# Storing and reloading a tile slot piece by piece in a fused Fourier and gradient kernel

### What does this kernel compute?

```python
def _L0_conv_ref(x, W):              # 32 x 32 low modes, mixed over channels
    xf = jnp.fft.rfft2(x, axes=(1, 2))
    low = xf[:, :modes, :modes, :]
    out_low = jnp.einsum('bxyc,xycd->bxyd', low, W.astype(xf.dtype))
    out_f = jnp.pad(out_low, ...)
    return jnp.fft.irfft2(out_f, s=(h, w), axes=(1, 2))
...
def _L1_conv_ref(x):                 # size of the Sobel gradient of the pooled image
    pooled = _avg_pool3_same(x)
    grad_x = _depthwise3(pooled, kx)
    grad_y = _depthwise3(pooled, ky)
    return jnp.sqrt(grad_x * grad_x + grad_y * grad_y + EPSILON)
...
x = x + _L0_conv_ref(_gn(x), L0_conv_W)
x = x + _L1_conv_ref(_gn(x))
```

### What was edited?

A tile's stores are no longer all waited for before its first load. Each column group has a semaphore for its stores, in place of one for each slot. SyncE issues the store of group 0, then that of group 1, waits for group 0's, issues group 0's two loads, then the store of group 2, waits for group 1's, and so on. The bytes, the number of transfers and the work of the other engines are the same. In the last turn, the loads of the strips are issued after all four stores of the tile have landed.

```diff
-        x_out = [sem(f"x_out{i}") for i in range(XSLOTS)]
+        x_out = [sem(f"x_out{i}") for i in range(PH)]
...
         def stores(n, k):
-            each = 16 * PH * (TILES // XSLOTS)
-            if k % XSLOTS == 0:
-                return n * (each + 16 * PH) + 16 * PH * (k // XSLOTS + 2)
-            return n * each + 16 * PH * (k // XSLOTS + 1)
+            return 16 * (n * (TILES + 1) + k + 2)
...
-                def load(n, k):
-                    for r in range(RB):
-                        row = (RB * k + r) * VALID
-                        for e in range(PH):
+                def load(n, k, columns=range(PH)):
+                    for e in columns:
+                        for r in range(RB):
+                            row = (RB * k + r) * VALID
                             sp.dma_start(xb[e * ROWS:(e + 1) * ROWS, k % XSLOTS, r, 1:1 + UP, :],
                                          x[n, row:row + ROWS, e, :].rearrange("h (u c) -> h u c", c=CH)
                                          ).then_inc(x_in[k % XSLOTS], 16)
...
-                def store(n, k):
+                def store(n, k, e):
                     slot, row = k % XSLOTS, RB * k * VALID + 2
-                    for e in range(PH):
-                        ...
+                    first = e * ROWS + 2
+                    dst = out[n, row:row + RB * VALID, e, :].rearrange("(r h) (u c) -> h r u c", r=RB, c=CH)
+                    if k == 0:
+                        sp.dma_start(out[n, 0:2, e, :].rearrange("h (u c) -> h u c", c=CH),
+                                     xb[e * ROWS:e * ROWS + 2, slot, 0, 1:1 + UP, :]).then_inc(x_out[e], 16)
+                    sp.dma_start(dst, xb[first:first + VALID, slot, :, 1:1 + UP, :]).then_inc(x_out[e], 16)
...
                         sp.wait_ge(out_done, n * STEPS + (k + 1) * HG)
-                        store(n, k)
+                        alone(sp, passed)
+                        after = k + XSLOTS
+                        for e in range(PH + 1):
+                            if e < PH:
+                                store(n, k, e)
+                            if e > 0:
+                                sp.wait_ge(x_out[e - 1], stores(n, k))
+                                alone(sp, passed)
+                                if not (last and after >= TILES):
+                                    load(n + after // TILES, after % TILES, range(e - 1, e))
                         if last and k in (0, TILES - 1):
                             load_strip_y(1 if k else 0)
-                        after = k + XSLOTS
-                        if last and after >= TILES + CG:
-                            continue
-                        sp.wait_ge(x_out[k % XSLOTS], stores(n, k))
-                        if last and after >= TILES:
+                        if last and TILES <= after < TILES + CG:
                             load_strip(after - TILES)
-                        else:
-                            load(n + after // TILES, after % TILES)
```

More of the change, by code:

```diff
@@ L846, in _ @@
                             sp.dma_start(out[cg * B + b, STRIP0 + 2:, e, :].rearrange("h (u c) -> h u c", c=CH),
-                                         xb[rows, cg, r, 1:1 + UP, :]).then_inc(x_out[cg], 16)
-                for slot in range(XSLOTS):
-                    sp.wait_ge(x_out[slot], stores(TURNS - 1, TILES - XSLOTS + slot) + (16 * B * PH if slot < CG else 0))
+                                         xb[rows, cg, r, 1:1 + UP, :]).then_inc(x_out[e], 16)
+                for e in range(PH):
+                    sp.wait_ge(x_out[e], stores(TURNS - 1, TILES - 1) + 16 * B * CG)
             @block.gpsimd
```

### What did one profiled run look like?

The page is one execution under the profiler, slowest core; times in us unless marked ns, Lnnn a source line. Parts: engine busy times, 40 slices in busy tenths (PEclk is TensorE's granted clock), DMA queues, the critical chain, the costliest instruction groups (busy, mean ns, idle before and its releaser), DMA issues.

```text
span 4693.4 us, 136611 instructions
## 1 busy us (share of the span) xinstructions
PE 4122.4 (88%) x48474; PEld 2563.2 (55%) x48474; DVE 3815.7 (81%) x5959; ACT 3137.7 (67%) x4490; POOL 549.0 (12%) x1025
## 2 busy tenths in 40 slices
PE   5899886369999989999998999899989998999984
PEld 2334333246666665656565666566656665666553
DVE  5999996558888878878887889788978897888874
ACT  1222223448887877877787878787878887887764
POOL 2000000011111111111111111111111111111000
PEclk9999997579999999999999999999999999999997
DMA  9999993077777767776766767677767776777764
GB/s 296 389 379 381 384 388 125 1 185 172 168 175 169 173 153 164 165 172 152 170 165 154 173 159 177 146 170 163 182 153 173 171 181 161 167 171 167 181 133 100
DMA packets 203101, 893.06 MB, mean 190 GB/s; under 512 B 53425, under 2 KB 53874, under 8 KB 130738
## 3 DMA queue, kind: packets, MB, share of 16 engines
q1 hardware_dynamic: 177202, 859.92, 68.3%
q0 software_dynamic: 25216, 24.37, 2.4%
HBM read 603.03 MB, written 281.09 MB: 188 GB/s over the span
## 4 chain that ended last, share of the span: by engine, by line
PE 69%; issue 6%; DMA 1%; SPq 1%; ACT 0%; DVE 0%; POOL 0%; POOLq 0%; ACTq 0%; DVEq 0%
PE gps L994 50%; PE yps L935 15%; PE mps L913 3%; PE mps L935 1%; DMA strip_y<-aside 0%; DMA g_t<-strip_y 0%; DMA out_dram<-xb 0%; SPq L808 0%; ACT aside L1062 0%; PE mps L968 0%; DMA xb<-x_dram 0%; SPq L833 0%; DMA first_modes<-mixed_modes 0%; SPq L778 0%; POOL stage L873 0%
## 5 line engine op out<-in xcount | busy, mean ns | idle before, releaser
L994 PE MATMUL gps<-phi,hmat 64*128 64x512 f32 (+1 forms) x10368 | 1636.9, 400 | 20.8 <-issue 15.3
L1088 ACT ACTIVATE sq<-gps 128x1024 f32<-128x1024 f32 x1168 | 1199.6, 1027 | 556.6 <-PE gps L994 556.5
L994 PE MATMUL gps<-plo,hmat 64*128 64x512 f32 (+1 forms) x10368 | 1519.6, 375 | 31.4 <-issue 31.3
L994 PEld LDWEIGHTS gps<-phi,hmat 64*128 64x128 f32 x10368 | 869.6, 189 | 559.1 <-issue 464.1
L994 PEld LDWEIGHTS gps<-plo,hmat 64*128 64x128 f32 x10368 | 962.7, 189 | 220.1 <-issue 43.9
L1149 DVE TENSOR_TENSOR xb<-xb,yps 128x520 f32<-128x520 f32 x1152 | 798.0, 693 | 310.6 <-PE yps L935 310.0
L1166 DVE TENSOR_TENSOR ssum<-sq 128x512 f32<-128x512 f32 x1168 | 808.7, 692 | 294.7 <-ACT sq L1088 222.0
L1098 ACT ACTIVATE mag<-ssum,eps_t,gscale 128x512 f32<-128x512 f32 x1152 | 939.2, 815 | 0.0
L1176 DVE SCALAR_TENSOR_TENSOR xb<-xb,mean,mag 128x516 f32<-128x516 f32 x1152 | 865.2, 751 | 23.6 <-issue 23.2
L935 PE MATMUL yps<-g_t,eh_t 64*32 64x260 f32 x18432 | 809.4, 398 | 81.5 <-issue 80.3
L1157 DVE TENSOR_TENSOR plo<-xb,phi 128x520 fp32r<-128x520 f32 x1168 | 811.6, 695 | 23.1 <-ACT phi L1080 0.6
(11 more groups left out here) (105 smaller groups left out, 1418.4 us busy)
## 6 DMA issues: line engine op xcount, KB each, us to landing
xb<-x_dram SPq DMA_DIRECT2D x1152, 256.0 KB, 6.0
xa<-x_dram SPq DMA_DIRECT2D x128, 2048.0 KB, 14.1
out_dram<-xb SPq DMA_DIRECT2D x576, 448.0 KB
raw<-mixed_modes POOLq DMA_DIRECT2D x484, 32.0 KB, 5.1
mixed_modes<-split SPq DMA_DIRECT2D x8, 1024.0 KB
strip_y<-aside POOLq DMA_DIRECT2D x256, 16.2 KB, 5.6
g_t<-strip_y SPq DMA_DIRECT2D x4, 1040.0 KB, 12.7
wt<-w_dram POOLq DMA_DIRECT2D x32, 128.0 KB, 12.0
```

The lines of the kernel that those rows point to most:

```text
L994: last = T.matmul(gps[s.two][:, d].rearrange("p (r v) -> p r v", r=RB)[:, blocks], hmat[rows, v, d, near], part[rows, s.three, blocks, u * ...
L1088: A.activation(sq[:, s.two], gps[s.two][:], ACT.Square).then_inc(sq_done, 1)
```

### How long did it take before?

| | |
|---|---|
| time, median of 3 | 4731.84 us (4731.21 to 4737.86) |
| the profiled execution's own time | 4694.97 us |
| its span | 4693.4 us |
| TensorE matmul busy | 4122.4 us, 88% |
| VectorE busy | 3815.7 us, 81% |
| ScalarE busy | 3137.7 us, 67% |
| mean granted clock of TensorE | 0.948 |
| HBM read and written | 603.03 MB and 281.09 MB |
| chain that ended last | PE 69%, issue 6%, DMA 1%, SPq 1% |

### What did the forecast say?

The prediction took TensorE to bound the kernel where the change acts, and only its "issue" losses to move the time: 4731.8 - 17 = 4715 us, with a range of 4665 to 4765 us.

### Did it help?

The edit saved 4.0% of the run time.

The changed kernel takes 4544.52 us, median of 4 runs (4544.00 to 4557.19), against 4734.85 us before (4731.21 to 4741.47, 4 runs). The ratio is 0.9603, with a 95% interval of 0.9582 to 0.9624: 190 us or 4.0% faster. The profiled executions show 151 us of it, 4542.6 us against 4693.4 us, because the profiled one of before was itself some 40 us quicker than its timed runs. What follows explains the spans.

A forecast was written before the change was run, and what follows sets the result against it.

The forecast's parts named there:

- earlier loads are worth nothing: Gradient pass: TensorE waited for the loaded tile only once, 0.4 us, so loads landing earlier gain nothing by themselves.
- the mechanism: TensorE's "issue" gaps, 171.3 us in 97 gaps, read as instruction fetches that stand behind data in the DMA engines.
- a shorter queue and a longer busy stretch nearly cancel: At the DMA engines, fetches meet a shorter queue but the busy stretch is longer without pause; small gain, 17 us.
- a tenth of 171.3 us: Estimated gain from TensorE's "issue" gaps: 17 us.
- The three rows of "issue": TensorE's "issue" losses before the change: 80.3 + 46.6 + 44.4 = 171.3 us in 97 gaps, 3.6% of the run.
- at most one column group's loads outstanding: In the DMA queue after the change: at most about two stores' and one column group's loads outstanding, against 2 MB of loads.
- The rival that was named: Mixed reads and writes keep DMA engines full, TensorE's gaps grow a fifth, 34 us, to 4766 us; slower: chance 0.26.

### Why was the prediction wrong?

**The main cause.** The time fell by 4.0% because TensorE's instructions come through the same DMA engines as the data, and the changed kernel no longer queues 2 MB of loads ahead of them. With the loads held to two column groups (1 MB) under way and all of them still behind the last store, the kernel took 4539.8 us against 4737.9 us beside it, ratio 0.9586 (0.9543 to 0.9629); the whole change has 0.9603 (0.9582 to 0.9624). With three groups (1.5 MB) under way, and the same finer semaphores and order of loads, it took 4669.7 us.

**Right: earlier loads are worth nothing.** The prediction said that TensorE waited for a loaded tile for 0.4 us in all, so that loads landing earlier gain nothing. With all loads still behind all stores, but both held to two groups under way, the kernel took 4532.0 us, no slower than with the early loads, though TensorE now waited 26.0 us for the loads of tiles (and 34.9 us for those of the strips at the end, where the changed kernel loses 37.5 us). With early loads behind stores that were issued all at once it took 4664.4 us, 1.5% faster only.

**Right, as far as the runs show it: the mechanism.** It read TensorE's "issue" gaps as instructions that stand behind data. The middle half of its gaps over 0.6 us ends 1.35 to 1.60 us behind the end of a packet of the instruction queue, the "issue" gaps stand a whole number of 256 TensorE instructions apart in 62 of 77 cases, and in the kernel before such packets start 0.26 times in a us in the pause between stores and loads, and 0.05 times in a us while the loads are queued. The Trainium skill, in Runtime: NRT & Kernel Launch, section "Instruction fetch mechanics", says that an engine's instructions are refilled in blocks of 16 KiB by a queue of the sequencer's own. The trace agrees, with 388 packets and 6.36 MB. It calls the cost of a block's boundary "mostly hidden", and there this case differs: "issue" gaps over 0.6 us came to 147 us between 1050 and 4400 us.

**Wrong: that a shorter queue and a longer busy stretch nearly cancel.** This is the step that failed. The prediction took a tenth of 171.3 us, 17 us, as a guess with no row behind it, and set against the shorter queue that the engines' busy stretch would be longer and have no pause. The three rows of "issue" fell from 171.3 to 95.2 us, by 44%, not by 10%. The two sides were far from equal: "issue" gaps that start 12 us or more after a tile's first store, from the load phase on, fell from 106 to 23 us, and those that start earlier rose from 42 to 59 us (34 and 48 us by a border 0.3 us away). The missing pause isn't shown to be what costs this, for with the pause kept and only the loads held back the early gaps rose too, to 63 us. Nor does it count how long the engines are busy: in that kernel the data queue's share of the engines rose from 68.3% to 71.2%, and the time fell as far as in the changed kernel, where the share was 64.0%. One reading was off as well: the prediction had at most one column group's loads outstanding, and the last two groups' four loads go out together.

**Missing: two further terms.** In the gradient pass TensorE's idle time fell by 92 us, of which those three rows are 76 us. Its waits for the operands that GpSimd prepares fell too, from 49.8 to 21.6 us, while the row with the waits for the strips rose from 21.4 to 37.5 us. And its busy time fell by 58 us. Part of that is clock: in the whole pass TensorE was busy for 254 us at the lower level, 1.2 GHz, before the change and for 172 us after it, and the mean granted clock from 1050 to 4400 us rose from 0.97 to 0.99. Low stretches go with gaps: 40 of the 41 from 1050 to 4500 us of the kernel before had a gap of 1.5 us or more in them or a few us ahead of them. The matmuls on `phi` took 643 ns each at the lower level and 394 ns at the upper one, so an estimate from these rows is that the clock gave back some 32 us, or 41 us if all work took twice as long there. The other 17 to 26 us of the 58 no row explains. 92 + 58 = 150 us, the whole difference of the spans, 4693.4 - 4542.6 = 151 us. So each us of idle time that went took 0.6 us of busy time with it, and the prediction counted the idle time alone. The timed runs differ by 190 us; the other 40 us are that the profiled run of before was quicker than its timed runs, and no row shows why.

**The rival that was named** (the mixed stream hits more instruction packets, 4766 us) did not come about. Holding back only the stores, with the loads in one burst behind them, gave about that time, 4769.7 us (ratio 1.0074, 1.0046 to 1.0102), and there nothing is mixed.

**Still open.** Each kernel has one profiled execution, so the gaps in us have no interval; only the times have one. How much is queued when an instruction packet is asked for isn't in the trace, only when the packet starts. That it waits in line behind the data is inferred from those starts and from the ordered times with 2, 1.5 and 1 MB of loads under way. Why TensorE waits less for GpSimd's operands wasn't followed up, and why holding back only the stores is 0.7% slower than before wasn't tried.

### What carries over to other kernels?

In a kernel whose bounding engine runs through long, unrolled code, add up its "issue" gaps and look at the DMA share just before each: if they stand at the end of a burst of large transfers, try having fewer bytes under way, not fewer bytes. No row here gives the right bound ahead of time, so try more than one: two groups of 512 KB in place of four gave 4.1% and three gave 1.3%, with the stores and their place before the loads unchanged. A prefetch that is never waited for is not free, and a gap can cost clock behind it too. An "issue" row can also hold waits of another kind, as the two for the strips here; look at where its longest gaps stand.

### What did the runs show of the hardware?

- Packets of the instruction queue (16.4 KB, some 0.9 to 1.4 us each once started) seldom start while 8 KB data packets fill the DMA engines: 0.05 a us against 0.26 a us in the pause just before, in the kernel before.
- TensorE goes on about 1.4 us after the end of such a packet (middle half of the "issue" gaps before the change: 1.35 to 1.52 us).
- The loss isn't in proportion to what is queued: against the kernel before in the same comparison, 1.5 MB of loads under way in place of 2 MB gained 1.3%, and 1 MB gained 4.1%.
- With the loads held back, the "issue" gaps left over stood mostly in the first 12 us, in which the four stores (1.8 MB at once) are under way: 63 of 72 us, against 42 of 147 us before.
